# The remainder of a query's two-part split: a negated identity matmul and a ScalarE copy in place of a VectorE subtraction

## The edit

A constant `neg_ident`, the identity times -1, is made in the first phase. VectorE's subtraction `q2 = b_prep - q1` at unit 4 is gone. At unit 7 TensorE multiplies `q1` by `neg_ident` and accumulates onto `b_prep`, which then holds the remainder, and ScalarE copies it to `q2`. A semaphore `q2_mm` orders the two; the DMAs of the parts and the later users of the bank wait for `q2` as they did.

```diff
@@ -110,6 +110,7 @@
             sxT_all=sb("sxT_all", [P, B, N]),
             ident=sb("ident", [P, P]),
             ident_bf=sb("ident_bf", [P, P], BF16),
+            neg_ident=sb("neg_ident", [P, P], F32R),
             causal=sb("causal", [P, N], BF16),
             causalT=sb("causalT", [P, P], BF16),
             neg_half=sb("neg_half", [P, T * NH]),
@@ -209,7 +210,7 @@
 
     early_in, w_in, p_const, v_const = sem("early_in"), sem("w_in"), sem("p_const"), sem("v_const")
     wa_mm, wqk_mm, wqk_in = sem("wa_mm"), sem("wqk_mm"), sem("wqk_in")
-    V_CONST, V_FIRST, V_WQK = 24, 3, 5
+    V_CONST, V_FIRST, V_WQK = 25, 3, 5
     x_in = [sem(f"x_in{i}") for i in range(B)]
     adj_in = [sem("adj_in0"), sem("adj_in1")]
     S = {n: sem("g_" + n) for n in (
@@ -395,6 +396,7 @@
 
                 if n == 0:
                     ch.step(nc.vector.tensor_copy(k["ident_bf"][:], ident[:]))
+                    ch.step(nc.vector.tensor_scalar(k["neg_ident"][:], ident[:], -1.0, None, ALU.mult))
                     ch.step(nc.vector.tensor_reduce(pick_dn[:], ident[:].rearrange("p (d n) -> p n d", n=NH), AX.X, ALU.add))
                     ch.step(nc.vector.tensor_reduce(pick_nd[:], ident[:].rearrange("p (n d) -> p n d", n=NH), AX.X, ALU.add))
                     dve.wait_ge(w_in, 16 * SMALL)
@@ -784,7 +786,7 @@
     b_tail = psum("b_tail", [P, N])
 
     S = {n: sem("f_" + n) for n in (
-        "p1", "p1_reduced", "p2", "p2_exp", "seeded", "values", "added", "sums", "OT", "mT", "mrow", "minus_max",
+        "p1", "p1_reduced", "q2_mm", "p2", "p2_exp", "seeded", "values", "added", "sums", "OT", "mT", "mrow", "minus_max",
         "live01",
         "minus_max_1",
         "gate_mm", "SG", "sgT", "w_chain", "sgT_read", "logit", "gexp", "weight", "on", "on_used", "mix_chain", "mixed",
@@ -1060,12 +1062,9 @@
 
             def between(bt, n, u):
 
-                _, _, ending, _, ahead = heads(bt, n)
+                _, _, ending, _, _ = heads(bt, n)
                 t1, t2, nx = bt.shift(-1), bt.shift(-2), bt.shift(1)
                 mixed_h = mixed[:].rearrange("p t (n d) -> p (t n) d", n=NH)
-                if u == 4 and ahead.real():
-                    dve.wait_ge(S["q1"], ahead.g + 1)
-                    nc.vector.tensor_tensor(q2[:], b_prep[:], q1[:].bitcast(F32), ALU.subtract).then_inc(S["q2"], 1)
                 if u == (7, 8, 9, 8)[n] and ending.real():
                     dve.wait_ge(S["values"], (ending.g + 1) * T)
                     dve.wait_ge(live_in, (ending.bt.num + 1) * 16 * NE)
@@ -1152,6 +1151,9 @@
                     act.wait_ge(S["q"], ahead.g + 1)
                     wait(act, qs_in[(ahead.n - 1) % NH], (ahead.bt.num + (ahead.n - 1) // NH + 1) * 48)
                     nc.scalar.activation(q1[:], b_prep[:], ACT.Copy).then_inc(S["q1"], 1)
+                if u == 7 and ahead.real():
+                    act.wait_ge(S["q2_mm"], ahead.g - 1)
+                    nc.scalar.activation(q2[:], b_prep[:], ACT.Copy).then_inc(S["q2"], 1)
                 if n == 0 and u == 2 and nx.real():
                     wait(act, ks_in[(nx.par + 1) % 2], (nx.half + nx.par) * 48)
                     nc.scalar.activation(s1[:], sxT[:, nx.num], ACT.Copy).then_inc(S["s1"], 1)
@@ -1319,6 +1321,10 @@
                         pe.wait_ge(S["q2"], nxt.g + 1)
                     nc.tensor.matmul(b_prep[:], k["wqk"][:, ahead.n], KS[0:KROWS, ahead.bt.par, ahead.n], start=True,
                                      stop=True).then_inc(S["q"], 1)
+                if u == 7 and ahead.real():
+                    pe.wait_ge(S["q1"], ahead.g + 1)
+                    nc.tensor.matmul(b_prep[:], k["neg_ident"][:], q1[:], start=False, stop=True,
+                                     skip_group_check=True).then_inc(S["q2_mm"], 1)
                 if n == 1 and nx.real():
                     if u == 8:
                         if ahead.real():
```

## The program it belongs to

```python
sx = jnp.einsum('bsh,ndh->bnsd', x, hl_w) + hl_b[None, :, None, :]
q = jnp.einsum('bnsd,neod->bneso', sx, wq)
k = jnp.einsum('bnsd,nod->bnso', sx, wk)
v = jnp.einsum('bnsd,nod->bnso', sx, wv)
scores = jnp.einsum('bnesd,bntd->bnest', q, k) * d ** 0.5 + causal
att = jax.nn.softmax(scores, axis=-1)
qkv = jnp.einsum('bnest,bntd->bnesd', att, v)
```

## The kernel as it stood

| | |
|---|---|
| median of 3 runs | 1246.3 us (1241.85 to 1251.68) |
| the profiled execution: its own time, its span | 1242.66 us, 1240.9 us |
| mean granted TensorE clock in it | 0.949 |
| busy, share of the span: PE | 1071.9 us, 86% |
| DVE | 967.9 us, 78% |
| ACT | 793.6 us, 64% |
| POOL | 692.1 us, 56% |
| chain that ended last: PE, DVE, ACT, issue | 59%, 20%, 7%, 6% |

### Profiler output for the unedited kernel

The page is one execution under the profiler, slowest core; times in us unless marked ns, Lnnn a source line. Parts: engine busy times, 40 slices in busy tenths (PEclk is TensorE's granted clock), DMA queues, the critical chain, the costliest instruction groups (busy, mean ns, idle before and its releaser), DMA issues.

```text
span 1240.9 us, 21938 instructions
## 1 busy us (share of the span) xinstructions
PE 1071.9 (86%) x7335; PEld 586.4 (47%) x7335; DVE 967.9 (78%) x2573; ACT 793.6 (64%) x1504; POOL 692.1 (56%) x615
## 2 busy tenths in 40 slices
PE   5787888699899999899999999999999899999843
PEld 3554454354445545454544454545455445544421
DVE  5997996566878787888888888888888888798542
ACT  5786886167576667666666766676667676666610
POOL 4676774023546555555565655556465656555653
PEclk9998999599999999998999999999999999999965
DMA  6322340676464747474736364656565564743000
GB/s 194 120 93 87 127 111 1 99 99 90 60 94 62 106 64 101 66 97 61 96 62 95 62 96 76 90 81 89 80 88 81 77 95 62 108 68 51 11 9 8
DMA packets 74528, 99.72 MB, mean 80 GB/s; under 512 B 8240, under 2 KB 35280, under 8 KB 74416
## 3 DMA queue, kind: packets, MB, share of 16 engines
q1 hardware_dynamic: 74416, 98.32, 48.9%
HBM read 21.36 MB, written 4.19 MB: 21 GB/s over the span
## 4 chain that ended last, share of the span: by engine, by line
PE 59%; DVE 20%; ACT 7%; issue 6%; POOL 5%; DMA 2%; SPq 0%; POOLq 0%; ACTq 0%; DVEq 0%
PE b_out L1280 12%; PE b_p L1239 12%; PE b_p L1260 8%; PE b_sum L1293 7%; DVE b_p L947 4%; ACT s_prob_j L1216 4%; PE b_tail L1227 3%; PE b_tail L1381 3%; PE b_hp L613 3%; PE b_p L1244 2%; POOL rstd L310 2%; DVE s_row_max L952 2%; DVE e L368 2%; DVE fo L1105 2%; ACT b_p L1199 1%
## 5 line engine op out<-in xcount | busy, mean ns | idle before, releaser
L947 DVE CUSTOM_DVE_ANT_0 b_p<-b_p,causal 128x512 f32<-128x512 f32 (+1 forms) x512 | 316.3, 634 | 80.1 <-PE b_p L1239 78.3
L899 POOL TENSOR_TENSOR s_prob<-s_prob,s_prob_j 128x512 f32<-128x512 f32 x192 | 254.4, 1348 | 206.4 <-DVE minus_max L961 134.7
L1216 ACT ACTIVATE s_prob_j<-b_p 128x512 f32<-128x512 f32 x384 | 226.3, 589 | 116.3 <-PE b_p L1260 115.7
L1216 ACT ACTIVATE s_prob<-b_p 128x512 f32<-128x512 f32 x256 | 152.7, 597 | 152.8 <-PE b_p L1260 150.0
L1239 PE MATMUL b_p<-KS,QS_low 96*128 96x256 f32 (+3 forms) x512 | 175.0, 400 | 9.5 <-DVE s_row_max L947 4.2
L952 DVE TENSOR_REDUCE s_row_max<-b_p 128x2 f32<-128x512 f32 (+1 forms) x192 | 131.7, 686 | 46.6 <-PE b_p L1244 46.1
L1260 PE MATMUL b_p<-QS_high,KS 98*128 98x512 f32 x320 | 146.1, 457 | 19.0 <-ACT b_p L1199 17.4
L1199 ACT ACTIVATE b_p<-causalT 128x512 f32<-128x512 bf16 x255 | 153.3, 601 | 8.2
L1239 PE MATMUL b_p<-KS,QS_high 96*128 96x256 f32 (+3 forms) x512 | 156.9, 363 | 1.2
L1239 PEld LDWEIGHTS b_p<-KS,QS_low 96*128 96x128 f32 x512 | 91.2, 198 | 124.7 <-issue 41.2
L1260 PE MATMUL b_p<-QS_low,KS 98*128 98x512 f32 x320 | 142.4, 445 | 7.5 <-ACT b_p L1199 5.2
(11 more groups left out here) (171 smaller groups left out, 2080.3 us busy)
## 6 DMA issues: line engine op xcount, KB each, us to landing
QS_low<-q SPq DMA_DIRECT2D x96, 256.0 KB, 5.6
QS_high<-q SPq DMA_DIRECT2D x96, 256.0 KB, 6.7
adj<-in_adj SPq DMA_DIRECT2D x16, 1024.0 KB, 5.6
KS<-s SPq DMA_DIRECT2D x48, 256.0 KB, 5.6
live<-live SPq DMA_DIRECT2D x64, 128.0 KB, 9.0
x_all<-in_x SPq DMA_DIRECT2D x16, 256.0 KB, 5.8
out<-fo SPq DMA_DIRECT2D x16, 256.0 KB, 5.7
QS_low<-mrow SPq DMA_DIRECT2D x32, 16.0 KB
```

Of the source, the lines that this page charges most:

```text
L899: nc.gpsimd.tensor_tensor(to, to, prob_j[:, v - T], ALU.add).then_inc(S["added"], 1)
L947: nc.vector.tensor_tensor_reduce(out=src, in0=src, in1=k["causal"][:, N - width:N], scale=1.0, scalar=-3e38, op0=ALU.add, op1=ALU.max, acc ...
L1216: nc.scalar.activation(prob(h, v).rearrange("p e q -> p (e q)"), b_p2[:, v % 2], ACT.Exp, scale=SCALE).then_inc(S["p2_exp"], 1)
```

## Expected

TensorE was taken as the tightest engine in the second phase, VectorE next. From 1246.3 us, -35 for the removal, +15 for matmuls and +9 for the copy wait gave 1235, moved to 1237 us, range 1218 to 1260.

## Measured

Change in run time: +2.1%.

The changed kernel takes 1270.7 us (1269.67 to 1273.93, 4 runs) beside 1244.1 us of the kernel before: a ratio of 1.0214, 95% interval 1.0181 to 1.0248. Its profiled execution took 1269.95 us, with a span of 1268.2 us and a mean granted TensorE clock of 0.940 (0.949 before).

A forecast was written before the change was run, and what follows sets the result against it.

The forecast's parts named there:

- the sum: Whole kernel: 1246.3 - 35 (removal) + 15 (added matmuls) + 9 (wait for the copy) = 1235 us, moved to 1237.
- The removal frees 69 us of VectorE's queue: Second phase, VectorE: 0.69 us subtraction and about 0.43 us wait gone per head, 62 heads; 35 us returns as time.
- The sign taken for VectorE's weight: Second phase: 65.5 us in 800 of TensorE weight-load idling for VectorE's row maxima, read as VectorE's order holding TensorE up.
- The half: Guessed share of VectorE's 69 us that returns, 35 us, as TensorE's matmuls of values and sums cover part of the delay.
- A 512-column matmul per head: TensorE, second phase: one added matmul per head at 0.24 us, 62 of them costing 15 us on the time-setting engine.
- ScalarE's copy is mostly free: 0.58 us copy where ScalarE idles for TensorE; except head 1, value projection waits about 0.6 us, 15 times, 9 us.
- The strongest case for slower: TensorE's own work already covers VectorE's delay, nothing returns, 15 + 9 us added: 1270 us; slower by over 1%, chance 0.20.

## Review

### Why the prediction was wrong

1237 us was forecast, 1218 to 1260, and 1270.7 us was measured, 26.6 us over the kernel before. The main cause of the slowdown is one that was not in the sum: VectorE's centring of the tail (it subtracts the mean from a finished batch, once a batch in head 0) meets GpSimd's second add of probabilities in the other order. The added matmul of head 3 puts TensorE back by 0.23 us; VectorE's first maximum of the next batch's head 0 then starts 0.27 instead of 0.12 us behind the negated maxima that release GpSimd, so GpSimd's second add starts ahead of the centring. The centring takes 1.78 instead of 0.70 us in 13 of the 16 batches. Behind it TensorE stands, for 0.98 us each time (12.8 us in 13 waits; busy 2.98 of the first 4.73 us of head 0 instead of 3.83). In every second batch its granted clock then falls to 1.2 GHz for 6.8 us, and that head takes 2.67 us longer. With GpSimd made to wait for the centring, the changed kernel took 1249.9 us: 20.8 us back from a wait alone. With the head-3 matmul cut to 16 columns it took 1248.9 us.

Point by point:

- **The removal frees 69 us of VectorE's queue, and half of that, 35 us, returns as time: this is the step that failed in the sum.** The busy time and the wait were read rightly, 0.69 and 0.43 us per head, but with the subtraction gone and nothing in its place the kernel took 1237.1 us beside 1243.8 of the kernel before on the same chip: 6.7 us, a fifth of the term. Only head 0 became shorter (15.25 to 14.62 us). The sign taken for VectorE's weight was that TensorE waits for its maxima, 65.5 us in 800; with the subtraction gone these waits were still 64.5 us, while VectorE's own waits for TensorE's scores went from 63.1 to 113.4 us. In most heads VectorE was itself held by TensorE, and the freed time went into that wait. The half was a guess, with no row behind it.
- **No order between VectorE and GpSimd stood in the sum, so the overlap was put at nothing: this is the step that failed in the mechanism.** It is worth 20.8 us: with GpSimd made to wait, the kernel was 6.1 us over the one before instead of 26.6.
- **A 512-column matmul per head costs 0.24 us, 15 us in all.** The 0.24 is right (the scores behind it start 0.23 us later), but most of the 15 us isn't paid. With GpSimd's wait added and head 1's remainder made one unit earlier, every matmul and copy is in place, and the kernel took 1237.9 us, next to 1237.1 us with neither subtraction nor matmuls and copies (ratios to before of 0.9964 and 0.9952). Their profiled executions are 3.2 us apart. Where the rest of the delay is taken up stays open.
- **ScalarE's copy is mostly free, save in head 1, where the value projection waits: 9 us.** This held. TensorE waits for the copy there, 8.6 us in 13 waits of its weight loads, and with head 1's remainder made one unit earlier the kernel took 8.4 us less; on top of GpSimd's wait, 10 to 12 us less.
- **The strongest case for slower was 1270 us, "nothing comes back".** The time is met by luck: it was built of 15 us of matmuls, of which little is paid, and without the overlap that cost 20.8 us.

In the distance between forecast and measured, the removal weighs 28 us and the overlap 21; the matmuls, put too high, hid some 12 to 14 us of it.

From the runs, 1243.8 - 6.7 (removal) + 8.4 (wait in head 1) + 20.8 (overlap and low clock) = 1266.3 us. Of the 4.4 us that are left to 1270.7, 3.6 are the difference between moving head 1's remainder alone (8.4) and on top of GpSimd's wait (12.0), and 0.8 are what is left of the added work. The 12.0 compare two chips and are 10 by the ratios, so neither part is firm.

How the 20.8 us divide is known only roughly. In batches without low clock, head 0 is 15.70 us with the overlap and 14.73 with GpSimd's wait: 0.97 us in 13 batches, 12.6 us. Six stretches at 2.67 us are 16 us. The sum is more than 20.8 us because these figures come from single profiled executions, which are 26.3 us apart (spans of 1268.2 and 1241.9 us), the one with the wait being the fastest of its ten. The three kernels with a long centring (the changed one, with head 1's remainder moved, and with the subtraction kept) spent 44.4, 44.4 and 51.2 us at the lower clock, the five with a short one 6.8 to 23.9 us, so the two go together in these profiles. The Trainium skill, "TensorE: Matmul & The Clock Gate", section "What's actually happening", ties the two levels of the clock to how busy TensorE has been of late. The stretches behind TensorE's thinned start of head 0 agree with that, but the very same start (2.98 of 4.73 us) was followed by a fall in one batch and by none in the next, and with the head-3 matmul cut the centring was short, TensorE as busy as before, and 23.9 us of low clock remained. What decides it in a given batch stays open.

### What to carry to other kernels

Before an operation is added to the busiest engine, look at what the other engines do within some tenths of a microsecond of each other behind it: where a VectorE instruction with two SBUF inputs and a GpSimd one met here, the order of their starts decided which was long (0.70 or 1.78 us for the one, 1.74 or 1.28 for the other), and a shift of 0.15 us turned it round. Where such a pair stands on the path, fix the order with a semaphore rather than leave it to timing. Before time taken off a second engine is counted, read its own waits too: where it waits for the first engine, as VectorE did for 63.1 of 800 us, the freed time can go into that wait, and a share of its busy time overstates what comes back.

### What the runs showed of the hardware

- A wait added to GpSimd (0.78 us, once a batch) made a kernel 1.6% faster (1270.7 to 1249.9 us), through the order of two instructions alone: the centring is 0.69 us behind the wait, and 1.78 us when it starts 0.04 us behind GpSimd's add.
- Another instruction was stretched beside GpSimd in the kernel before: the variance's small `tensor_scalar` on 16 elements takes 0.99 us there beside GpSimd's third add, and 0.17 us in the changed kernel, where that add is over. This doesn't show in the head's time: head 0 is 14.62 us where it takes 0.96 us (head-3 matmul cut), 14.73 us where it takes 1.18 us (GpSimd's wait), and 15.70 us where it takes 0.17 us and the centring is long.
- The long centring and the removal add up. Head 0 without low clock is 15.25 us before, 14.62 with the subtraction gone, 16.34 with the centring long and the subtraction kept, and 15.70 with the centring long and the subtraction gone: 1.1 us for the centring, as much as it was stretched by (1.08), and 0.63 for the subtraction.
- The low clock settled into a strict pattern: in the changed kernel a 6.8 us stretch in head 0 of every second batch from batch 4 to 14, and the head 18.34 to 18.38 us in each. With head 1's remainder made one unit earlier the pattern was another, nine stretches of 3.4 us and two of 6.8, and the total the same 44.4 us.
